# Regrouping scores and shifted scores into three phases in an attention and feed-forward block on eight cores

## The edit

The loop over halves becomes three phases. Groups 0 to 3 (batch 0) have their scores as whole groups of four lanes among the projections, in four PSUM banks. Then eight mixed steps take the scores of a half of batch 1 beside the shifted scores of a half of batch 0; the exponential is taken for one lane at a time, on three banks in turn. Then the shifted scores of groups 4 to 7 are whole groups. Three warm-up matmuls are left of the seven that follow the first ten, the second key projection comes after the first queries, both halves of every batch-1 key and query projection are copied by ScalarE, there are four probability buffers instead of three, and bank assignments and semaphores follow. At the end ScalarE and GpSimd share the mix of the gate (`step_scaled`, `mix_gate`), GpSimd does the step and the final sum of batch 0 (`stepped`, `result_of`), and the work of batch 1's second normalisation goes ahead of the gates of batch 0.

```diff
-    LAG = 5
-    PROBS = 3
+    HALVES = 2 * GROUPS
+    MIXED = HALVES // 2
+    PROBS = 4
...
 # TensorE
+            def scores_whole(n):
+                rows_placed(n)
+                if n:
+                    pe.wait_ge(max_done, 2 * n)
...
+                for c in range(C):
+                    for h in (2 * n, 2 * n + 1):
+                        for l in range(PAIR):
+                            last = score_matmul(h, l, c)
+                last.then_inc(scores_ready, 2)
+
+            def mixed(k):
+                h, x = MIXED + k, mixed_half(k)
+                rows_placed(h // 2)
+                pe.wait_ge(max_done, h - 1)
+                pe.wait_ge(max_placed[x // 2], 16)
...
+                    pe.wait_ge(lane_exp_done, PAIR * (k - 1) + 1)
                 for c in range(C):
                     for l in range(PAIR):
+                        last_s = score_matmul(h, l, c)
+                        last_x = shifted_matmul(turn_bank(k, l), x, l, c)
...
+            def shifted_whole(n):
+                j = n - GROUPS // 2
+                pe.wait_ge(max_placed[n], 16)
...
-            keys(0, 1)
-            keep_warm(WARM_AFTER_KEYS)
             x_transposed(0)
             keep_warm(WARM_AFTER_X)
             queries(0, 0)
-            for h in range(STEPS):
-                scores_and_shifted(h)
...
+            keys(0, 1)
+            scores_whole(0)
+            queries(0, 1)
+            values(0, 0)
+            scores_whole(1)
+            max_transposed(0)
+            values(0, 1)
+            x_transposed(1)
+            scores_whole(2)
+            max_transposed(1)
+            keys(1, 0)
+            queries(1, 0)
+            scores_whole(3)
+            max_transposed(2)
+            keys(1, 1)
+            queries(1, 1)
+            for k in range(MIXED):
+                mixed(k)
...
+            shifted_whole(4)
+            max_transposed(7)
+            heads_transposed(0, 0)
+            over_keys(2)
+            shifted_whole(5)
+            att_transposed(0, 0)
+            over_keys(3)
+            shifted_whole(6)
+            heads_transposed(0, 1)
+            over_keys(4)
+            shifted_whole(7)
+            att_transposed(0, 1)
+            over_keys(5)
             project_chunk_out(0, 0)
+            over_keys(6)
             project_chunk_out(0, 1)
             heads_transposed(1, 0)
+            over_keys(7)
...
 # ScalarE
+            def step_scaled(b, c):
+                here = slice(c * P, (c + 1) * P)
+                act.wait_ge(step_done[C * b + c], 1)
+                for f in range(FC):
+                    last = nc.scalar.activation(mix_r[b][:, f, here], step[b][:, f, here], ACT.Copy,
+                                                scale=cols[:, MU_R + f:MU_R + f + 1])
+                last.then_inc(mix_r_scaled, 1)
...
+            for e in range(PARITIES):
+                keys_out(1, 0, e)
+            for e in range(PARITIES):
+                queries_out(1, 0, e)
...
 # VectorE, the end
-            mix_gate(0, 0)
...
+            x2_normalised(1, 0)
+            x2_normalised(1, 1)
+            for c in range(C):
+                stepped(1, c)
+                mix_keys(1, c)
             for c in range(C):
                 gated(0, c)
...
 # GpSimd, the end
+            for c in range(C):
+                x2_deviation(0, c)
+            stepped(0, 0)
+            stepped(0, 1)
+            mix_gate(0, 0)
+            x2_deviation(1, 0)
+            x2_deviation(1, 1)
+            mix_gate(0, 1)
             for c in range(C):
                 gate_of(0, c)
             for c in range(C):
-                x2_deviation(1, c)
+                mix_gate(1, c)
+            for c in range(C):
+                result_of(0, c)
```

More of the change, by code:

```diff
@@ L93, in flamingo_block, with score_bank, mixed_half, turn_bank @@
         gate_r, result = each("gate_r", B, [P, C, D]), each("result", B, [P, C, D])
[L96 to L111, removed]
-        MAXIMA = V[0:LANES * C, T:T + P]
[L113 to L118, removed]
+        ps = es.enter_context(nc.psum_tensor("ps", [P, 8, 512], F32))
+        S0, S1, S2, S3, X0, X1, V, G = (ps[:, i, :] for i in range(8))
+        PAIRS = (ps[:, 0:2], ps[:, 2:4], ps[:, 4:6])
+        TURN = (G, X0, X1)
+        def score_bank(h, l):
+            return ps[:, PAIR * (h % 2) + l, :]
+        def mixed_half(k):
+            return k ^ 1
+        def turn_bank(k, l):
+            return TURN[(PAIR * k + l) % len(TURN)]
+        def whole_pair(n, half):
+            return PAIRS[((0, 2), (1, 0), (2, 1), (0, 2))[n - GROUPS // 2][half]]
+        MAXIMA = V[0:LANES * C, T:T + P]
+        K_BANK = [[X0, G], [X1, X0]]
+        XT_BANK = [[S0, S1], [G, X0]]
+        Q_BANK = [[X1, V], [G, X1]]
+        V_BANK = [[X0, X1], [V, V]]
+        PV_BANK = [V] * (GROUPS - 2) + [G, V]
+        HEADS_BANK = [[G, G], [X0, X1]]
+        O_BANK = [[S2, S3], [S0, S1]]
         CHUNK = O_BANK
-        GATE_BANK = [[S1, S1], [X1, S0]]
+        GATE_BANK = [[G, V], [X0, X1]]
         x_loaded, ctx_loaded = sems("x_loaded", B), sems("ctx_loaded", B)
@@ L194, in keys @@
                 pe.wait_ge(w_loaded["k"], 16)
[L195 to L200, removed]
+                if b:
+                    if f == 0:
+                        pe.wait_ge(v_copied, C)
+                    else:
+                        pe.wait_ge(xnt_done[1], B)
                 to_features(K_BANK[b][f][:, 0:T], "k", f, ctx_in[b], k_ready)
@@ L218, in queries @@
                     pe.wait_ge(xnt_done[half], b + 1)
-                if b:
-                    pe.wait_ge(k_placed[1], FC * b + f + 1)
+                if b and f:
+                    pe.wait_ge(k_placed[1], FC + 1)
                 to_features(Q_BANK[b][f][:, 0:T], "q", f, xnt[b], q_ready)
@@ L226, in values @@
                 pe.wait_ge(w_loaded["v"], 16)
-                if b == 0:
-                    pe.wait_ge(k_placed[1], c + 1)
+                if b == 0 and c == 0:
+                    pe.wait_ge(k_placed[1], 1)
+                elif b == 0:
+                    pe.wait_ge(q_placed[1], 1)
                 elif c == 0:
-                    pe.wait_ge(q_placed[1], FC * B)
+                    pe.wait_ge(maxt_done, PER_BATCH)
                 else:
@@ L235, in values, with lane_of @@
                 to_tokens(V_BANK[b][c][:, 0:D], "v", ctx_in[b], c, v_ready)
+            def lane_of(h, l):
+                j = PAIR * (h % 2) + l
+                return slice(PAD * j, PAD * (j + 1))
             def score_matmul(h, l, c):
[L238 to L241, removed]
+                b, f, e = group_of(h // 2)
+                lane = lane_of(h, l)
+                return nc.tensor.matmul(score_bank(h, l)[:, c * BAND:(c + 1) * BAND],
                                         q_rows[b][lane, f, e, c * P:(c + 1) * P],
@@ L244, in score_matmul, with shifted_matmul, rows_placed @@
                                         skip_group_check=True)
[L246 to L251, removed]
+            def shifted_matmul(bank, h, l, c):
+                b, f, e = group_of(h // 2)
+                lane = lane_of(h, l)
+                return nc.tensor.matmul(bank[:, c * BAND:(c + 1) * BAND], k_rows[b][lane, f, e, c * P:(c + 1) * P],
                                         q_rows[b][lane, f, e, c * HALF:c * HALF + BAND], start=True, stop=True,
                                         skip_group_check=True)
-            def scores_free(h):
-                n = h // 2
+            def rows_placed(n):
                 b, f, e = group_of(n)
@@ L259, in scores_free @@
                 pe.wait_ge(q_placed[e], FC * b + f + 1)
-                if h >= 2:
-                    pe.wait_ge(max_done, h - 1)
-                elif h == 0:
+            def scores_whole(n):
+                rows_placed(n)
+                if n:
+                    pe.wait_ge(max_done, 2 * n)
+                else:
                     for half in range(FC):
                         pe.wait_ge(xnt_done[half], 1)
[L267 to L279, removed]
-                else:
-                    for half in range(FC):
-                        pe.wait_ge(xnt_done[half], B)
@@ L299, in shifted_half @@
-            def shifted_half(h):
-                shifted_free(h)
-                for c in range(C):
[L302 to L311, removed]
+                            last_s.then_inc(scores_ready, 1)
@@ new lines, in mixed @@
+                            last_x.then_inc(shifted_ready, 1)
+            def shifted_whole(n):
+                j = n - GROUPS // 2
+                pe.wait_ge(max_placed[n], 16)
+                if j == 0:
+                    pe.wait_ge(max_done, HALVES - 1)
+                    pe.wait_ge(lane_exp_done, 2 * MIXED - 1)
+                else:
+                    pe.wait_ge(max_done, HALVES)
+                    pe.wait_ge(half_exp_done, 2 * j - 1)
+                for c in range(C):
+                    for half in range(2):
@@ L312, in shifted_whole @@
```

(124 more changed lines are left out.)

221 lines of the change are left out of this document (82 added, 139 removed).

## What the kernel has to compute

```python
x = x + tanh(g_xattn[0]) * attn(layernorm(x), ctx)      # x, ctx: (16, 256, 256); 16 heads of 16
x = x + tanh(g_ffn[0]) * ffn(layernorm(x))

def attn(query, c):                                      # q, k, v: projections with bias
    scores = einsum('bhqd,bhkd->bhqk', q, k) / 4         # kept only where |q - k| <= 64
    return softmax(scores) @ v @ Wo.T + bo

def ffn(x):                                              # x_prev: x shifted by one token
    xr, xk = mu_r * x + (1 - mu_r) * x_prev, mu_k * x + (1 - mu_k) * x_prev
    return sigmoid(xr @ W_r.T) * (square(relu(xk @ W_k.T)) @ W_v.T)
```

## The kernel as it stood

| | |
|---|---|
| time, median of 3 runs | 88.77 us (88.73 to 89.18) |
| profiled execution, its own time | 88.94 us |
| span of the profiled core (8 cores: 83.0 to 87.1) | 87.1 us |
| TensorE matmul busy | 69.1 us (79%) |
| VectorE busy | 46.9 us (54%) |
| ScalarE busy | 33.3 us (38%) |
| GpSimd busy | 29.2 us (34%) |
| chain that ended last: TensorE, VectorE, ScalarE | 64%, 10%, 7% |

### One profiled run, no edit

One profiled execution on the slowest core, in us unless ns is written; L12 is line 12 of the kernel. 1 busy time (PEld: TensorE's weight loads), 2 busy tenths in 40 slices (PEclk: granted clock), 3 DMA queues, 4 the chain that ended last, 5 costly groups with the idle time before them and its releaser, 6 DMA issues.

```text
span 87.1 us, 1706 instructions; the slowest of 8 cores (83.0 to 87.1 us)
## 1 busy us (share of the span) xinstructions
PE 69.1 (79%) x577; PEld 47.0 (54%) x577; DVE 46.9 (54%) x212; ACT 33.3 (38%) x69; POOL 29.2 (34%) x65
## 2 busy tenths in 40 slices
PE   6945999799998878987785996975799954199950
PEld 2304764656666545654553764632599831199830
DVE  0340010499976776536696634749982717970070
ACT  6000203653336546645557548330364213015300
POOL 3073000019990441707180839176002053000220
PEclk9999999999999999999999999999999999655899
DMA  1969992000000000000000000000000000300003
GB/s 21 272 139 331 206 318 101 0 0 0 9 6 0 0 2 0 9 0 6 0 2 8 2 0 6 8 0 4 0 0 0 0 0 0 120 8 0 0 1 119
DMA packets 2553, 3.70 MB, mean 42 GB/s; under 512 B 432, under 2 KB 1136, under 8 KB 2544
## 3 DMA queue, kind: packets, MB, share of 16 engines
q1 hardware_dynamic: 2544, 3.58, 14.7%
HBM read 3.02 MB, written 0.52 MB: 41 GB/s over the span
## 4 chain that ended last, share of the span: by engine, by line
PE 64%; DVE 10%; ACT 7%; DMA 7%; issue 6%; POOL 2%; SPq 1%; DVEq 0%; ACTq 0%
PE ps L188 13%; PE ps L182 11%; PE ps L241 11%; DMA ctx_in<-ctx_t 7%; PE ps L406 6%; PE ps L343 5%; PE ps L385 5%; PE ps L250 4%; ACT probs L558 4%; PE ps L432 2%; PE ps L211 2%; PE ps L370 2%; DVE result L793 1%; POOL rstd L870 1%; ACT q_rows L528 1%
## 5 line engine op out<-in xcount | busy, mean ns | idle before, releaser
L715 DVE CUSTOM_DVE_ANT_0 masked<-ps,mask 128x192 bf16<-128x192 f32 x64 | 18.9, 351 | 7.1 <-PE ps L241 7.0
L241 PE MATMUL ps<-k_rows,q_rows 32*128 32x192 f32 x128 | 14.8, 346 | 3.2 <-ACT probs L558 2.5
L241 PEld LDWEIGHTS ps<-k_rows,q_rows 32*128 32x128 f32 x128 | 10.2, 184 | 7.8 <-issue 7.8
L250 PE MATMUL ps<-q_rows,k_rows 32*128 32x192 f32 x128 | 13.0, 347 | 0.0
L558 ACT ACTIVATE probs<-ps 128x768 f32<-128x768 f32 x12 | 9.7, 810 | 7.7 <-PE ps L250 7.7
L858 POOL TENSOR_SCALAR_AFFINE_SELECT probs<-probs 128x256 f32<-128x256 f32 (+1 forms) x14 | 7.1, 510 | 15.4 <-ACT probs L558 15.4
L250 PEld LDWEIGHTS ps<-q_rows,k_rows 32*128 32x128 f32 x128 | 8.8, 184 | 0.9 <-issue 0.9
L886 POOL TENSOR_SCALAR gate_r<-gate_r,half_gate 128x256 f32<-128x256 f32 x4 | 1.9, 478 | 18.8 <-ACT gate_r L591 18.8
L868 POOL TENSOR_SCALAR var<-mv 128x1 f32<-128x1 f32 (+1 forms) x6 | 2.0, 330 | 18.3 <-DVE mv L671 18.2
L182 PE MATMUL ps<-ctx_in,weight_k 128*128 128x256 f32 x16 | 6.0, 525 | 2.6 <-DMA ctx_in<-ctx_t 2.3
L406 PE MATMUL ps<-mix_k,weight_kf 128*128 128x128 f32 x32 | 5.9, 353 | 2.2 <-DVE mix_k L771 2.2
(11 more groups left out here) (68 smaller groups left out, 104.3 us busy)
## 6 DMA issues: line engine op xcount, KB each, us to landing
x_in<-x SPq DMA_DIRECT2D x2, 256.0 KB, 4.2
ctx_in<-ctx_t SPq DMA_DIRECT2D x2, 256.0 KB, 5.8
out<-result SPq DMA_DIRECT2D x4, 128.0 KB, 1.7
weight_k<-w_k SPq DMA_DIRECT2D x1, 256.0 KB, 3.6
weight_q<-w_q SPq DMA_DIRECT2D x1, 256.0 KB, 5.7
weight_v<-w_v SPq DMA_DIRECT2D x1, 256.0 KB, 6.5
weight_o<-w_o SPq DMA_DIRECT2D x1, 256.0 KB, 7.6
weight_kf<-w_kf SPq DMA_DIRECT2D x1, 256.0 KB, 7.6
```

Of the source, the lines that this page charges most:

```text
L241: return nc.tensor.matmul(score_banks(h)[:, l, c * BAND:(c + 1) * BAND], q_rows[b][lane, f, e, c * P:(c + 1) * P], k_rows[b][lane, f, e, c ...
L250: return nc.tensor.matmul(shifted_banks(h)[:, l, c * BAND:(c + 1) * BAND], k_rows[b][lane, f, e, c * P:(c + 1) * P], q_rows[b][lane, f, e, ...
L715: last = nc.vector.tensor_tensor_reduce(out=masked[:, h % 2, l, c, :], in0=score_banks(h)[:, l, c * BAND:(c + 1) * BAND], in1=mask[:, c, : ...
```

## Timing with the edit

The edit saved 7.8% of the run time.

The changed kernel took 82.11 us (median of 4 runs, 81.36 to 82.49) against 88.97 us for the kernel before (4 runs, 88.73 to 89.19): a ratio of 0.922, 95% interval 0.914 to 0.930. The profiled execution took 82.44 us, with spans of 75.3 to 80.4 us on its eight cores. Ratios given with an interval leave disturbed runs out and medians do not, so a quotient of two medians can differ from the ratio beside it.

What follows compares the result with a forecast made beforehand. Bounds: batch-1 projection copies behind VectorE's maxima, paired lanes in the middle, and TensorE's gap and slow clock at the end. Sum: 88.8 - 3.0 - 1.5 + 2.5 - 4.5 = 82.3 us, range 78.5 to 87.0.

Steps and rivals of the forecast that it cites:

- The front: Before the first scores: four warm-up matmuls fewer and the second key projection behind the first queries, scores starting about 1.5 us sooner.
- The first phase: Scores among the projections: whole groups with both copies on ScalarE, 3.5 instead of 5.0 us each, saving 3.0 us.
- VectorE's copies standing behind its maxima: Among the projections before: VectorE's copies wait behind its maxima and start 2.50 us apart, two per group of scores.
- The middle: Scores and shifted scores, run as pairs of lanes before; named as a bound, but no saving entered in the sum.
- The crowded third phase: Later shifted scores: batch 1's exponentials and masks crowd there, eight halves left instead of five, giving back 2.5 us.
- The end: Last stretch: batch 1's deviations, step and mix ahead of batch 0's gates, some mixing off VectorE, saving 4.5 us.
- a gap of 5.97 us: Near the end: TensorE out of work from 69.99 to 75.96 us; 3.5 us of it were to go.
- the slow clock: Behind the gap: sixteen feed-forward matmuls take 3.75 us at clock 0.55, about 2.1 at full clock; 1.0 us saved.
- The other side: Whole groups leave TensorE waiting, the third phase queues, feed-forward ends up behind it: 90 us; chance of slower 0.11.

## Afterwards

### Why the prediction came out right, and where its steps did not

The prediction was 82.3 us with a range of 78.5 to 87.0, and the kernel took 82.11 us, 6.9 us less than before. Distances below are those between marks in TensorE's timeline, medians over the eight cores.

**Main cause.** The three phases of attention are 6.3 us shorter, and the new order of the end keeps the kernel from losing most of that again. The new front and attention alone, with the old end behind them, made the kernel 2.8 us faster by medians (84.55 against 87.31 us) and 4.0 us by its fastest run (83.28): from the last sum over keys to the last matmul it needs 25.1 us where the old kernel needs 21.1. So 4.0 us are given back. Of these 2.4 are idle time of TensorE, which right behind the last sum over keys waits for batch 0's normalised values and mix three times; the rest is longer busy time. The order of the end alone, put on the old kernel, made it 4.8 us faster (ratio 0.945, interval 0.932 to 0.958): batch 1's deviations come ahead of batch 0's gates on GpSimd, TensorE is idle for 1.3 us of that stretch instead of 4.2, and its clock stays at 1.00. With both, the whole change is worth 6.9 us.

**The front** (forecast 1.5 us). Right: alone it made the old kernel 1.6 us faster (ratio 0.982, interval 0.972 to 0.992). In the changed kernel's own profile the first scores start 0.9 us sooner, a figure that varies with the loads.

**The first phase** (forecast 3.0 us, from whole groups at 3.5 us and both copies on ScalarE). The size was right, 16.73 to 13.87 us, and so was the pace of a whole group, 3.4 to 3.6 us. What had held the old phase up was read wrongly: the forecast put it on VectorE's copies standing behind its maxima. Timelines of the kernel before, core 5, one line for each engine's part of a link:

```profile
29.05 1.10 PE L182 MATMUL ps<-ctx_in,weight_k 128*128 128x256 f32 x4 [0.33 <-DVE q_rows L692]
30.19 0.56 ACT L528 ACTIVATE k_rows<-ps,cols 128x256 f32<-128x256 f32 x1 [0.63 <-PE ps L182]
30.86 0.54 DVE L692 TENSOR_SCALAR k_rows<-ps,cols 128x256 f32<-128x256 f32 x1 [0.85 <-ACT k_rows L528]
31.55 1.10 PE L182 MATMUL ps<-xnt,weight_q 128*128 128x256 f32 x4 [0.54 <-DVE k_rows L692]
```

VectorE was idle for 0.85 us before its copy and waited for ScalarE's. The link of 2.50 us is matmul, copy, copy, and the next projection waits until both copies of the last are out, because batch 1's four projections shared one bank (G in `K_BANK` and `Q_BANK`). In the changed kernel they stand in X1, G, X0 and X1, each in another bank than the one before it. With the second copies given back to VectorE on the new banks the phase grew by only 0.5 us. That the banks carry the rest is read from these lines and was not run by itself. With each group's scores issued as two halves, each waiting for its own banks, the phase even shrank to 12.53 us, so whole groups are a loss of 1.3 us there: one group's scores wait until all four banks of the last are read.

**The middle** (forecast: nothing). This was the step that the sum lacked. The eight steps with scores of batch 1 and shifted scores of batch 0 take 13.78 us instead of 16.96. Before, four of the eight took 2.03 us, each waiting for the exponential of a whole pair of lanes. Now the exponentials are taken lane by lane on three banks in turn, the next step waits for the first lane's alone, 0.50 us, and two steps take 3.31 us. With the wait for the second lane put back, all steps but the last took 2.03 us, the middle 15.87 us, and the kernel a ratio of 0.949 in place of 0.922. So 2.1 of the 3.2 us are that wait. The other 1.1 us sit in the first two steps, 2.50 and 2.71 us in the kernel before and 2.03 each in that run; their cause was not isolated. A projection's copies reach into the first, and a sum over keys and a value projection stand between the second and the next; two sums over keys have left the middle for the third phase.

**The crowded third phase** (forecast: 2.5 us given back there, since eight halves are left instead of five). It did not grow, 13.18 to 12.93 us, though it took over three shifted halves and two sums over keys: TensorE was idle for 2.6 us of it before and for 0.1 us after. A price came one stage later and was larger, 4.0 us, in batch 0's normalisation and feed-forward. The sum was right that a debt is due and wrong about where: no run shows the exponentials and masks of batch 1 lengthening the third phase.

**The end** (forecast 4.5 us: 3.5 of a gap of 5.97 us, 1.0 of the slow clock). Right in total for what the order is worth on the old attention, 4.8 us (3.7 to 6.0). The gap was read too long: from 69.99 to 75.96 us TensorE still had matmuls of 1.7 us and was idle for 4.2. Of these the order alone took 2.9 us, and TensorE's busy time behind the last sum fell by 2.3 us more, its clock no longer falling.

On the new attention the end was worth less: taking the whole new end out of the changed kernel cost 2.8 to 4.0 us by the times and 3.4 by the median distances. Nor did the gap and the low clock go there, as the forecast read. TensorE is idle for 5.1 us of the last stretch, 0.9 more than before, and on four cores of eight its clock still falls. The stretch is 20.87 us long on the four cores that keep the clock and 22.41 to 22.55 on the four that do not, against 21.1 before. The key mix of batch 0's second chunk, one VectorE instruction pair, stands behind both residuals of batch 1. TensorE has 0.53 us of work in 3 us, and on the slowest core it then runs on a granted clock of 0.66 for five:

```profile
63.11 0.18 DVE mv L682
63.29 0.51 DVE mix_k L786 x2
...
63.93 1.46 PE ps L412 x8
65.39 3.95 PE ps L192 x12
...
69.37 0.38 ACT gate_r L596
```

The chain of waits of the changed kernel shows it: TensorE waits for the mix, then twelve matmuls take 3.95 us, and batch 1's transposes wait behind them. With the mix moved ahead of the residuals the last stretch is 20.04 us on all eight cores, with the clock at 1.00, and the kernel took 79.38 us against 87.31 for the kernel before on the same chip (a ratio of medians of 0.909). The Trainium skill, "TensorE: Matmul & The Clock Gate", section "What's actually happening", describes two clock states, 1.2 and 2.4 GHz, the low one after idleness. This case agrees: sixteen matmuls take 3.75 us behind the gap of the kernel before and 2.12 us without it. But the same idle stretch, 2.48 us long on every core of the changed kernel, was followed by the low clock on four cores and not on the other four.

**The other side** (forecast: slower if whole groups leave TensorE waiting and the end backs up, 90 us). Both parts were real: 1.3 us of waiting for banks, and 4.0 us of backing up, of which the new end took 3.4 back.

So the total was right by luck, because terms that were off cancelled: 3.2 us that the sum did not have in the middle, against 4.0 us given back instead of 2.5, an end that on the new attention was worth 3.4 instead of 4.5, and a start 0.9 us sooner instead of 1.5.

### What to carry to other kernels

Price a reordered pipeline by where displaced work ends up, not by the phase that changes: here attention lost 6.3 us and the end took back 4.0 until it was reordered too. In an in-order queue, put what another engine is waiting for ahead of what only a later stage wants; one instruction pair in the wrong place cost 0.8 us on every core, and on half of them up to 1.7 us more by the clock behind it. Where a median over cores stands between two groups of cores, look at the cores one by one: the 21.6 us of the changed kernel's last stretch were four cores at 20.9 and four at 22.5. Where a loop is bound by one link between two engines, let the consumer wait for the first part of the result on a bank of its own.

### What the runs showed of the hardware

Two groups of matmuls on different lanes of 32 rows ran beside each other even when all of one were issued ahead of all of the other: sixteen in 0.95 us half by half, and in 0.93 us with the lanes taken in turn, where eight alone took 0.92 us in the kernel before. The Trainium skill says in "TensorE: Matmul & The Clock Gate", section "The mechanism", that a weight load for other rows of the array is pulled ahead of matmuls in flight, so that tiles overlap; these times agree.

The start of the first scores differs between cores by up to 4 us (10.0 to 14.2 us in the changed kernel) with the three phases behind it alike to 0.2 us, so a difference below 1 us between kernels is read better from distances in the trace than from the time of the slowest core.

Whether TensorE's clock fell behind one and the same idle stretch differed from core to core. The four kernels that have the changed kernel's end were idle for the same 2.48 us there on all cores, and the clock fell on four, seven, five and two of eight; where it fell, the last stretch was 1.5 to 1.7 us longer. With 0.46 us of idle time in that place, and again in the old kernel with the new order of the end (no idle time above 0.72 us), it fell on none.
